# Expert stages of a GNN and MoE kernel: the fourth expert's load issued behind the first gathers, and ring refills in two parts with a semaphore each

### Which function is being tuned?

```python
D, H, E = 256, 1024, 8                           # 8 experts, each token uses 2
logits = xt @ Wr + br
top_p, top_idx = jax.lax.top_k(softmax(logits), 2)
weights = top_p / top_p.sum(axis=-1, keepdims=True)
xn = (xt - mu) * jax.lax.rsqrt(var + LN_EPS)
xe = xn[None, :, :] * ln_g[:, None, :] + ln_b[:, None, :]
h = gelu(einsum('end,edh->enh', xe, W1) + b1[:, None, :])
y = einsum('enh,ehd->end', h, W2) + b2[:, None, :]
out = (weights[:, :, None] * y_of_the_two_experts).sum(axis=1)
```

### What was edited?

`second_split` loads expert 2 only, and the load of expert 3 is issued by SyncE in the expert stage, once the first four gathers have landed. Each refill is issued in two parts: the weights and bias of the up product once the last h of the expert that leaves has been taken, those of the down product once its last y has been summed. Each part has a semaphore of its own, and the down product waits for its part, with a `gate` increment behind the wait. `h_ready` starts at 1, like `y_summed`.

```diff
-    def load_split(self, eng, e, n, loaded):
-
-        to = self.big[:, :].rearrange("p (h s w) -> p s h w", h=2, s=RING)[:, e % RING]
-        eng.dma_start(to, self.split_weights[n].rearrange("p (h w) -> p h w", h=2)).then_inc(loaded, 16)
+    def load_split(self, eng, e, n, loaded, begin=0, end=WE):
+
+        to = self.big[:, :].rearrange("p (h s w) -> p s h w", h=2, s=RING)[:, e % RING, :, begin:end]
+        eng.dma_start(to, self.split_weights[n].rearrange("p (h w) -> p h w", h=2)[:, :, begin:end]).then_inc(loaded, 16)
...
     def second_split(self, eng, m):
-        for e in range(RING // 2, RING):
+        for e in range(RING // 2, RING - 1):
             self.load_split(eng, e, self.split_of(m, e), self.experts_late)
...
-    def fetch_bias(self, eng, m, e, loaded):
+    def fetch_bias(self, eng, m, e, loaded, begin=0, end=BIASW):
         s = e % RING
-        row = self.a[f"L{m}_ffn_b12"][e:e + 1, :].to_broadcast([P, BIASW])
-        eng.dma_start(self.acc[:, s * BIASW:(s + 1) * BIASW], row).then_inc(loaded, 16)
+        row = self.a[f"L{m}_ffn_b12"][e:e + 1, begin:end].to_broadcast([P, end - begin])
+        eng.dma_start(self.acc[:, s * BIASW + begin:s * BIASW + end], row).then_inc(loaded, 16)
...
             @block.sync
             def _(sp):
                 for s in range(XROWS):
                     sp.wait_ge(x_in[s], x_before[s] + 16)
-                sp.wait_ge(self.experts_late, 16 * (m + 1) * (RING // 2))
-                sp.sem_inc(expert_ready, RING // 2)
+                for e in range(RING // 2, RING):
+                    if e == RING - 1:
+                        self.load_split(sp, e, self.split_of(m, e), self.experts_late)
+                    sp.wait_ge(self.experts_late, 16 * (m * (RING // 2) + e + 1 - RING // 2))
+                    sp.sem_inc(up_ready, 1)
+                    sp.sem_inc(down_ready, 1)
                 for e in range(RING, E):
                     end = sp.value_load(self.texp[0:1, MTILES + e - RING:MTILES + e - RING + 1], min_val=1, max_val=MTILES + 1)
+                    sp.wait_ge(h_ready, end)
+                    sp.sem_inc(self.gate, 1)
+                    self.load_split(sp, e, m * (E - RING) + e - RING, up_refilled, 0, W1E)
+                    self.fetch_bias(sp, m, e, up_refilled, 0, H)
                     sp.wait_ge(y_summed, end)
                     sp.sem_inc(self.gate, 1)
-                    self.load_split(sp, e, m * (E - RING) + e - RING, refilled)
-                    self.fetch_bias(sp, m, e, refilled)
-                    sp.wait_ge(refilled, 32 * (e + 1 - RING))
-                    sp.sem_inc(expert_ready, 1)
+                    self.load_split(sp, e, m * (E - RING) + e - RING, down_refilled, W1E, WE)
+                    self.fetch_bias(sp, m, e, down_refilled, H, BIASW)
+                    sp.wait_ge(up_refilled, 32 * (e + 1 - RING))
+                    sp.sem_inc(up_ready, 1)
+                    sp.wait_ge(down_refilled, 32 * (e + 1 - RING))
+                    sp.sem_inc(down_ready, 1)
...
                 def up(i, e):
                     slot = e % RING
-                    pe.wait_ge(expert_ready, e + 1)
+                    pe.wait_ge(up_ready, e + 1)
                     pe.sem_inc(self.gate, 1)
                     pe.wait_ge(xT_ready, i + 1)
...
                 def turn_h(i):
-                    pe.wait_ge(h_ready, i + 1)
+                    pe.wait_ge(h_ready, i + 2)
...
                 def down(i, e):
 
                     slot = e % RING
+                    pe.wait_ge(down_ready, e + 1)
+                    pe.sem_inc(self.gate, 1)
                     for c in range(HC):
...
-                pe.sem_inc(expert_ready, RING // 2)
+                pe.sem_inc(up_ready, RING // 2)
+                pe.sem_inc(down_ready, RING // 2)
...
                 dve.sem_inc(y_summed, 1)
+                dve.sem_inc(h_ready, 1)
```

More of the change, by code:

```diff
@@ L2282, in experts @@
                 "x_turned", "x_step", "xT_ready", "h_full", "h_ready", "h_turned", "g_ready", "hT_ready", "y_full", "y_summed", "y_ready")
-            expert_ready, refilled, y_step = sem("expert_ready", "refilled", "y_step")
+            up_ready, down_ready, up_refilled, down_refilled, y_step = sem(
+                "up_ready", "down_ready", "up_refilled", "down_refilled", "y_step")
             x_steps = 3 if affine else 1
```

### Where does the old version spend its time?

How to read it: one execution, slowest core, us unless ns; L and a number is a source line. 1 busy time by engine, 2 the same in 40 slices (tenths; PEclk the granted TensorE clock), 3 DMA queues, 4 the chain that set the end, 5 groups by cost and what they waited for, 6 DMA issues and landing times. The chain is left out here.

```text
span 2095.4 us, 35452 instructions
## 1 busy us (share of the span) xinstructions
PE 1785.4 (85%) x10587; PEld 1546.9 (74%) x10587; DVE 1299.0 (62%) x3415; ACT 869.6 (41%) x1936; POOL 885.6 (42%) x860
## 2 busy tenths in 40 slices
PE   3888898977898989937999993898998747999997
PEld 2777777866787878836888883787887646888886
DVE  5766766725666667554666664655455765777774
ACT  3555645525454545302333332554454321333332
POOL 5777777737777777402434332200000001333332
PEclk9899999987999999958999997899999856999998
DMA  5888988877888888766262423477675494224262
GB/s 180 296 290 290 305 278 311 288 244 238 285 284 296 284 270 290 239 277 247 47 221 42 133 39 87 151 251 241 213 252 203 146 354 189 41 39 132 40 221 26
DMA packets 212736, 432.83 MB, mean 207 GB/s; under 512 B 25780, under 2 KB 123936, under 8 KB 208416
## 3 DMA queue, kind: packets, MB, share of 16 engines
q1 hardware_dynamic: 161848, 320.83, 42.5%
q0 software_dynamic: 48096, 106.74, 20.4%
q10 hardware_dynamic: 2568, 2.56, 0.4%
HBM read 256.77 MB, written 113.77 MB: 177 GB/s over the span
## 5 line engine op out<-in xcount | busy, mean ns | idle before, releaser
L1524 PEld LDWEIGHTS ps<-slots,rows 128*128 128x128 f32 x2504 | 371.9, 209 | 151.6 <-issue 70.3
L1524 PE MATMUL ps<-slots,rows 128*128 128x96 f32 x2504 | 398.4, 292 | 95.0 <-ACT slots L1315 32.3
L1392 DVE TENSOR_TENSOR sums<-sums,ps 128x192 f32 x626 | 219.8, 351 | 249.3 <-PE ps L1524 220.1
L1556 PE MATMUL ps<-fixed,sums 128*128 128x256 f32 x1280 | 365.4, 408 | 1.8 <-DVE sums L1397 1.8
L1189 POOL DMA_INDIRECT rows<-tab_h,gidx_node x311 | 301.9, 971 | 100.5 <-issue 89.4
L1189 POOL DMA_INDIRECT rows<-tab_x,gidx_node x305 | 301.0, 987 | 95.9 <-issue 85.7
L2464 ACT ACTIVATE x_all<-ps 128x512 f32<-128x512 f32 x188 | 113.2, 602 | 454.4 <-PE ps L2367 454.4
L2348 PE MATMUL ps<-ring,halves 128*128 x1128 | 290.2, 407 | 6.9 <-DVE halves L2415 3.7
L2379 PE MATMUL ps<-ring,halves 128*128 x752 | 282.4, 409 | 4.0 <-DVE halves L2420 4.0
L2009 PE MATMUL ps<-node_rows,blocks 128*128 128x512 f32 (+1 forms) x1200 | 257.6, 365 | 0.2 <-ACT blocks L1891 0.2
L1556 PEld LDWEIGHTS ps<-fixed,sums 128*128 128x128 f32 x1280 | 232.3, 204 | 20.5 <-DVE sums L1397 2.0
(11 more groups left out here) (253 smaller groups left out, 2706.5 us busy)
## 6 DMA issues: line engine op xcount, KB each, us to landing
ring<-split_weights SPq DMA_DIRECT2D x16, 4096.0 KB, 14.8
split_weights<-fixed SPq DMA_DIRECT2D x176, 256.0 KB
sums<-fixed SPq DMA_DIRECT2D x80, 560.0 KB, 7.7
slots<-tab_counts SPq DMA_DIRECT2D x40, 640.0 KB, 4.2
fixed<-in_ffn_units SPq DMA_DIRECT2D x88, 256.0 KB, 3.7
split_weights<-weight_pieces SPq DMA_DIRECT2D x80, 256.0 KB, 2.5
fixed<-fixed SPq DMA_DIRECT2D x19, 700.0 KB, 7.6
tab_counts<-scratch SPq DMA_DIRECT2D x20, 640.0 KB, 5.0
```

The costliest lines, as they stand in the source:

```text
L1392: v.tensor_tensor(to, to, sums_bank(t).rearrange("p (s w) -> p s w", w=WIN), ALU.add).then_inc(added, 1)
L1524: last = t_.matmul(sums_bank(t)[:, k * SLOTW:(k + 1) * SLOTW], rows[:, s * D + k * P:s * D + (k + 1) * P], self.onehots[:, h * SLOTW:(h + ...
L1556: last = t_.matmul(to, lhs, weights[:, at:at + D], start=(n == 0), stop=(n == PRODUCTS - 1))
```

### How fast was the old version?

| | before |
|---|---|
| median of 3 runs | 2099.77 us (2096.91 to 2099.78) |
| profiled execution, its own time | 2097.2 us |
| its span | 2095.4 us |
| mean granted TensorE clock | 0.905 of full speed |
| TensorE matmul busy | 1785.4 us (85%) |
| TensorE weight load busy | 1546.9 us (74%) |
| VectorE busy | 1299.0 us (62%) |
| GpSimd busy | 885.6 us (42%) |
| ScalarE busy | 869.6 us (41%) |
| first expert stage, from its first gather | from 949.5 us |
| second expert stage, from its first gather | from 1751.6 us, to the end |

### What was expected?

TensorE sets the pace in both expert stages, one tile of 128 slots every 6.69 us. 12.7 + 4.6 - 1 = 16.3 us off 2099.77 (other run 2097): about 2082.5 us, range 2077.5 to 2089.

### What happened to the run time?

Run time went down by 0.54%.

| | before | after |
|---|---|---|
| median of 6 runs | 2100.41 us (2096.91 to 2102.65) | 2090.18 us (2085.44 to 2095.49) |
| ratio, with its 95% interval | | 0.9946 (0.9931 to 0.9962) |
| span of the profiled execution | 2095.4 us | 2083.7 us |
| TensorE matmul busy | 1785.4 us | 1785.2 us |
| mean granted TensorE clock | 0.905 | 0.907 |

The kernel became faster by 10.2 us of the medians; the ratio of 0.9946 says 11.3 us, with an interval from 8.0 to 14.5 us (0.0038 and 0.0069 of 2100). The forecast was 16.3 us, and the time lies 1.2 us above the top of its range. The work is the same, TensorE's busy time too; what went is waiting.

A forecast was written before the change was run, and what follows sets the result against it.

The forecast's parts named there:

- the size of the refill stall: Second expert stage, refill of expert 3's ring slot for expert 7: the stall costs 12.7 us, all expected back.
- the turn of the waiting product: Second expert stage, expert 7's up product: its turn at 2033, the up part's signal coming near 2028, ahead of it.
- the start of the first stage: First expert stage: without the fourth load queues are free by about 947, TensorE starts near 952.3, not 956.88: 4.6 us won.
- a late load of expert 3 hurts nothing: Expert stages: the load issued later is not needed for some 100 us; no cost was entered for it.
- the added wait of each down product: Ahead of each down product, a wait and gate signal, 94 in all, mostly run ahead by the sequencer: 1 us allowed.
- the strongest way to slower: Each added wait stops weight loads running ahead: 0.25 us, 94 times, 23.5 us against 17.3 won: 2106 us; no chance given.
- the early issue: Second-stage refill: up part starts at the leaving expert's last h, about 9 us before y is summed; whole 12.7 us back.

### Why was the prediction right about the places and wrong about the size?

**Main cause of the outcome.** The kernel got faster because two waits of TensorE ended: a stall of 6.05 us at the refill for expert 7 in the second expert stage (a gap of 12.74 us between two scales of y became 6.69 us), and 4.63 us of the wait for the first gather of the first expert stage (7.38 us from issue to the first turn of x became 2.75 us), of which 0.27 us went back to a longer first pass at the low clock. That is 10.4 us, inside the measured 8.0 to 14.5 us. With only the refills in two parts the kernel was 7.1 us faster (4.4 to 10.1), with only the load moved 2.7 us (0 to 5.5); by the same kind of ratio the whole change gave 11.3 us, and the two add up to 9.8 us, inside its interval. The share of the moved load rests on the trace more than on the time, whose interval touches 0.

**The failed step: the size of the refill stall.** The prediction took the stall as the time between two turns of h, 2018.95 and 2051.76, less three periods, and got 12.7 us. Four tiles lie between them, since the turn at 2038.85 still ran on time. The chain of waits does not show it: after 2022.6 it runs through VectorE, SyncE and the DMA, and it comes back to TensorE only at 2043.08. So 12.7 us held one whole period of useful work: 12.74 - 6.69 = 6.05 us. The same slip put the turn of the waiting product at 2033; it was at 2039.9. The run with only the refills split settles it, for 12.7 us lies outside its interval. Nothing was given back elsewhere. The list of waits named the idle time as 3.2 us, and 3.2 us of idle with 2.9 us at the low clock behind it is all that this stall cost; the prediction's 12.7 us needed 9.9 us of idle, and this disagreement was there to be read. With 6.05 in place of 12.7 the forecast's own sum is 9.7 us, and 2099.77 less that is 2090.1 us. Measured were 2090.18; that they agree so closely is luck, for single runs spread over 10 us. (The stated sum of 16.3 us would have given 2083.5, not 2082.5: the point had been drawn 1 us towards the lower run.)

**Right: the start of the first stage.** Forecast 4.6 us, measured 4.63 us. With 12 MB in place of 16 MB the queues were free when the first gather was issued (33 GB/s in the microsecond from 950, where the kernel before moved 417 from 950 to 957), and it landed as fast as the one of the second stage. The fit to the second digit is partly luck: the queues were expected to be free by 947, 2.5 us ahead of a gather at 949.5; they ran empty near 949.4, 0.9 us ahead of a gather at 950.29, and with the load moved alone some 1.2 us ahead of it. The margin was less than half of the forecast one. The Trainium skill, "DMA: Bandwidth & Descriptors", section "Queues, rings and completion order", says that a DMA engine takes turns between the queues it has work for, packet by packet; the trace agrees weakly: beside a saturated queue the gather took 7.4 us in place of 2.75 us, and it was in by 956.88 while the queues still moved 294 GB/s over the next 5 us.

**Right: a late load of expert 3 hurts nothing.** In the second stage it is issued at 1753.71, 1.3 us after the first product starts, and its expert's turn is far off; no new gap between scales of y appears in either stage. From the first gather of that stage to its first scale there were 21.97 us with it in the kernel after and 24.65 us with the load moved alone, but 24.61 us with only the refills split, where nothing is loaded late; so a long start comes without it too.

**Right in result, too cautious in size: the added wait of each down product.** 1 us was allowed for the 94 waits, and 23.5 us, 0.25 us for each, was the strongest way to slower; no row gave either number. The step is 6.69 us in both kernels, tile after tile, so the cost is below what the records resolve.

**Not needed: the early issue.** The prediction credited the removal of the stall to the up part leaving 9 us earlier. Issued together at the last y, the two parts gave the same within noise (8.4 us faster, 5.0 to 11.8, against 7.1 us, 4.4 to 10.1), because the up half has landed after 8.2 us and its bias after 10.1 us, and the product's turn comes 12.6 us after the issue. A signal for the first half alone is what mattered: one signal for all comes at 15.1 us from the issue of the bias row. The same section of "DMA: Bandwidth & Descriptors" in the Trainium skill says that each engine takes the descriptors of a ring in order; the landings after 8.2 and 14.2 us of two halves issued 1.2 us apart agree. The slack exists because three tiles of other experts lie between the last tile of expert 3 and the first of expert 7 (the products at 2019.58, 2026.27 and 2032.96 in the timeline before); with none between, the early issue could matter, which wasn't tried.

**What stays open.** The profiled span fell by 11.7 us. Beside the 10.4 us, 1.18 us are the last down product of the first stage, and about 0.85 us the first pass of the second stage, both at a higher clock in the after profile; 0.79 us went the other way, the first gather coming later. The slow last product is not the change's: with only the load moved, and with only the refills split, it was as quick as after (4.25 and 4.30 us between the last scales, against 5.48 us before), and with both parts issued at the last y the same slow end came in the second stage instead (5.82 us against 4.25). What sets these dips was not looked for. The start of the second stage varies more than the change explains: from its first gather to its first scale of y the five profiles have 22.82 us (before), 21.97 (after), 24.65 (load moved), 24.61 (refills split) and 22.55 (both parts issued at the last y).

### What carries over to other kernels?

Size a stall by the gap between two marks that follow each other, one for each tile, less the steady gap; look whether the next gaps are shorter and make it good, and hold it against the idle time of the engine that sets the pace in the list of waits. A difference taken over several tiles needs a count of the tiles from that engine's timeline, since a chain of waits that leaves the engine doesn't show its work meanwhile. A transfer that misses its user by a few us can be cut in two with a signal each, the first needed half first, before anything is done to issue it earlier. A large load that isn't needed soon should not be queued ahead of the small gather that starts a stage.

### What did the runs show of the hardware?

- A short wait of TensorE cost about double. 3.19 us of idle time in a stretch at 2.4 GHz (granted clock 1.00) were followed by 12 products in 5.48 us at 1.2 GHz (0.50), which take 2.77 us at 2.4 GHz; 2.86 us were lost behind 3.19 us of waiting. The granted clock fell near 2041.9 (0.97 over the microsecond from 2041, 0.50 from 2042), some 2 us after TensorE had gone idle and while it still waited. With the load moved alone, the same stall, 3.28 us, cost less: the clock was still 1.00 when the products began again at 2044.53, fell near 2045.8 and was back at 1.00 by 2049.5; they took 4.44 us, and the gap between scales was 11.79 us against 12.74. The Trainium skill, "TensorE: Matmul & The Clock Gate", section "What's actually happening", says that the gate passes half or all of the clock pulses by recent activity, and that the point of the change varies from run to run; both levels and a varying point of the change are what these traces show.
- The first product of a stage after the gather took 5.16 us before and 5.43 us after in the first stage, 5.26 us and 4.41 us in the second, with the same instructions. In the two profiles with the longest start of the second stage, 24.65 and 24.61 us, the granted clock, once risen, was at 0.50 again for about 2 us.
- Beside the gathers and scatters of running tiles, the whole refill's 4096 KB of weights took 13.8 us to land and its bias row 15.1 us. Of two halves of 2048 KB issued 1.2 us apart, the first took 8.2 us and the second 14.2 us; a first half issued 9.45 us ahead of the second, in the kernel after, took 10.1 us.
- The reverse holds too: a scatter issued at 1066.97, beside a whole refill that had left at 1064.38, took 12.5 us to land, where the median of its stage is 3.8 us. In the kernel after, the slowest of that stage took 8.9 us, and the long gap between scales is gone.
